# Output projection as six rounded products, scores by pairs of graphs, last store by halves

### What does this kernel compute?

```python
# x: (64, 128, 256), adj: (64, 128, 128) bool; HEADS = 8, HEAD_DIM = 32, D_FF = 1024
nx = _layernorm(x, ln1_g, ln1_b)
q, k, v = ((nx @ W + b).reshape(B, S, HEADS, HEAD_DIM) for W, b in ((Wq, bq), (Wk, bk), (Wv, bv)))
scores = jnp.einsum('bqhd,bkhd->bhqk', q, k) / np.sqrt(HEAD_DIM)
scores = jnp.where(adj_mask[:, None, :, :], scores, NEG)
attn = jax.nn.softmax(scores, axis=-1)
out = jnp.einsum('bhqk,bkhd->bqhd', attn, v).reshape(B, S, H) @ Wo + bo
x = x + out
nx = _layernorm(x, ln2_g, ln2_b)
return x + jax.nn.gelu(nx @ W1 + b1, approximate=False) @ W2 + b2
```

### What does the change do?

- The output projection of a graph is made of six fp32r products (`oT_hi` by `wo_hi` and `wo_lo`, and `oT_lo` by `wo_hi`, for each half of the contraction) in place of two fp32 products. VectorE writes `oT_hi`; GpSimd makes the same product in full precision, `oT`, and subtracts to get `oT_lo`. ScalarE rounds `wo_hi`, GpSimd makes `wo_lo`.
- Scores are computed for both graphs of a pair at once and fill the four banks whole; the next pair's scores wait for all 16 heads of the pair before.
- For the last graph, the last two of eight parts of the down product go by halves of 128 columns into two other banks. What stands before them is added first. Each half is stored on its own, the second by ScalarE's queue.
- The order of calls is new on all engines. Among others, queries and values of pair 1 and the scores of graph 1 come earlier, the load of the Gelu table comes before the outputs of pair 1's second transposes, and output projections come later.

```diff
-        s_ps = [bank[2 + j][:, 0:KT * S].rearrange("p (k t) -> p k t", k=KT) for j in range(HPT)]
+
+        s_ps = [bank[2 + j][:, :].rearrange("p (u k t) -> p u k t", u=2, k=KT) for j in range(HPT)]
         pt_ps = bank[6][:, :].rearrange("p (h q) -> p h q", h=HPT)
...
-                sp.wait_ge(y_out, g + 1)
-                sp.dma_start(out_graphs[:, g:g + 1, :], xs[:, g:g + 1, :]).then_inc(out_done, 16)
-            sp.wait_ge(out_done, 16 * (PAIRS + 1))
+            sp.wait_ge(y_out, G - 1)
+            sp.dma_start(out_graphs[:, G - 2:G - 1, :], xs[:, G - 2:G - 1, :]).then_inc(out_done, 16)
+            sp.wait_ge(y_half_out[0], 1)
+            sp.dma_start(out[G - 1, :, 0:P], xs[:, G - 1, 0:P]).then_inc(out_done, 16)
+            sp.wait_ge(out_done, 16 * (PAIRS + 2))
...
+            def out_weights_lo():
+                pool.wait_ge(wo_hi_done, 1)
+                nc.gpsimd.tensor_tensor(wo_lo[:, :, :], wo_sb[:, :, :], wo_hi[:, :, :].bitcast(FP32),
+                                        ALU.subtract).then_inc(wo_lo_done, 1)
+
+            def heads_scaled(g):
+                pool.wait_ge(o_out, g + 1)
+                pool.wait_ge(r_in[g % 2], 64 * (g // 2 + 1))
+                if g > 1:
+                    pool.wait_ge(o_lo_done, g - 1)
+                nc.gpsimd.tensor_tensor(oT[:, g % 2, :, :], o_sb[:, g % 2, :, :], r_cols[:, g % 2, :, :],
+                                        ALU.mult).then_inc(o_scaled, 1)
+
+            def heads_lower(g):
+                pool.wait_ge(o_scaled, g + 1)
+                pool.wait_ge(o_hi_done, g + 1)
+                if g > 1:
+                    pool.wait_ge(wo_mm, g - 1)
+                nc.gpsimd.tensor_tensor(oT_lo[:, g % 2, :, :], oT[:, g % 2, :, :], oT_hi[:, g % 2, :, :].bitcast(FP32),
+                                        ALU.subtract).then_inc(o_lo_done, 1)
+
...
+            def out_weights_hi():
+                act.wait_ge(wo_in, 16)
+                nc.scalar.activation(wo_hi[:, :, :], wo_sb[:, :, :], ACT.Copy).then_inc(wo_hi_done, 1)
+
+            def last_store():
+                act.wait_ge(y_half_out[1], 1)
+                act.dma_start(out[G - 1, :, P:H], xs[:, G - 1, P:H]).then_inc(out_done, 16)
...
-            def heads_scaled(g):
+            def heads_upper(g):
                 dve.wait_ge(o_out, g + 1)
                 dve.wait_ge(r_in[g % 2], 64 * (g // 2 + 1))
                 if g > 1:
                     dve.wait_ge(wo_mm, g - 1)
-                nc.vector.tensor_tensor(oT[:, g % 2, :, :], o_sb[:, g % 2, :, :], r_cols[:, g % 2, :, :],
-                                        ALU.mult).then_inc(o_scaled, 1)
+                    dve.wait_ge(o_lo_done, g - 1)
+                nc.vector.tensor_tensor(oT_hi[:, g % 2, :, :], o_sb[:, g % 2, :, :], r_cols[:, g % 2, :, :],
+                                        ALU.mult).then_inc(o_hi_done, 1)
 
...
+            def part_out():
+                dve.wait_ge(xb2_done, PAIRS)
+                dve.wait_ge(y_part, 1)
+                nc.vector.tensor_tensor(xs[:, G - 1, :], y_ps(PAIRS - 1, 1), xs[:, G - 1, :], ALU.add).then_inc(y_part_out, 1)
+
+            def last_outputs(c):
+                part = slice(c * P, (c + 1) * P)
+                dve.wait_ge(y_part_out, 1)
+                dve.wait_ge(y_last, c + 1)
+                nc.vector.tensor_tensor(xs[:, G - 1, part], bank[UP_BANKS[PAIRS - 1][c]][:, 0:P], xs[:, G - 1, part],
+                                        ALU.add).then_inc(y_half_out[c], 1)
...
             pair_stats(2)
+            upper_half(1)
             scores_out(0, 0)
-            upper_half(1)
             scores_out(0, 1)
+            scores_out(1, 0)
+            scores_out(1, 1)
             values_out(0)
             variances(2)
+            mlp_upper(0)
             reciprocals(0)
-            mlp_upper(0)
-            scores_out(1, 0)
+            pair_stats(3)
+            variances(3)
             pair_norm(2)
-            mlp_upper(1)
-            scores_out(1, 1)
-            mlp_upper(2)
             weights_out(0)
+            scores_out(2, 0)
+            values_out(1)
             upper_half(2)
-            values_out(1)
-            pair_stats(3)
-            scores_out(2, 0)
             reciprocals(1)
             scores_out(2, 1)
+            pair_norm(3)
+            mlp_upper(1)
             weights_out(1)
-            variances(3)
-            heads_scaled(0)
+            mlp_upper(2)
             mlp_upper(3)
             mlp_upper(4)
+            mlp_upper(5)
+            heads_upper(0)
+            scores_out(3, 0)
             reciprocals(2)
-            scores_out(3, 0)
             scores_out(3, 1)
+            values_out(2)
+            weights_out(2)
             residual(0)
...
-            def scores(g, ks=range(KT)):
-                i, toks = g // 2, slice(g % 2 * S, g % 2 * S + S)
-                if g > 0:
-                    pe.wait_ge(z_done, HEADS * g)
+            def scores(i, ks=range(KT)):
+                if i > 0:
+                    pe.wait_ge(z_done, 2 * HEADS * i)
                 for k in ks:
                     pe.wait_ge(k_out, KT * i + k + 1)
-                    pe.wait_ge(q_out, KT * i + k + 1)
-                    for j in range(HPT):
-                        rows = slice(D * j, D * j + D)
-                        mm = nc.tensor.matmul(s_ps[j][:, k, :], q_sb[rows, i, k, toks],
-                                              k_sb[rows, i, k, toks], start=True, stop=True)
+                    pe.wait_ge(q_out, KT * i + (k + 1 if i > 0 else KT))
+                    for u in range(2):
+                        toks = slice(u * S, u * S + S)
+                        for j in range(HPT):
+                            rows = slice(D * j, D * j + D)
+                            mm = nc.tensor.matmul(s_ps[j][:, u, k, :], q_sb[rows, i, k, toks],
+                                                  k_sb[rows, i, k, toks], start=True, stop=True)
                     if k == KT - 1:
                         mm.then_inc(s_mm, 1)
 
...
-                pe.wait_ge(wo_in, 16)
-                pe.wait_ge(o_scaled, g + 1)
+                pe.wait_ge(wo_lo_done, 1)
+                pe.wait_ge(o_hi_done, g + 1)
                 if g < G - 1:
                     pe.wait_ge(o_out, g + 2)
                 else:
                     pe.wait_ge(x1_done, G - 1)
                 for k in range(KT):
-                    mm = nc.tensor.matmul(wo_ps, oT[:, g % 2, k, :], wo_sb[:, k, :], start=(k == 0), stop=(k == KT - 1))
+                    for w in (wo_hi, wo_lo):
+                        nc.tensor.matmul(wo_ps, oT_hi[:, g % 2, k, :], w[:, k, :],
+                                         start=(k == 0 and w is wo_hi), stop=False)
+                pe.wait_ge(o_lo_done, g + 1)
+                for k in range(KT):
+                    mm = nc.tensor.matmul(wo_ps, oT_lo[:, g % 2, k, :], wo_hi[:, k, :], start=False, stop=(k == KT - 1))
                 mm.then_inc(wo_mm, 1)
...
                     for u, (a, b) in enumerate(((h_hi, w2_hi), (h_hi, w2_lo), (h_lo, w2_hi))):
                         mm = nc.tensor.matmul(y_ps(i, j), a[:, n % HB, toks], b[:, f, :],
-                                              start=(f == 0 and u == 0), stop=(f == FT - 1 and u == 2))
-                    if f == FT - 1:
+                                              start=(f == 0 and u == 0),
+                                              stop=(f == (FT - 1 if 2 * i + j < G - 1 else FT - 3) and u == 2))
+                    if 2 * i + j == G - 1 and f == FT - 3:
+                        mm.then_inc(y_part, 1)
+                    elif f == FT - 1:
                         mm.then_inc(y_mm, 1)
                     elif j == 1:
+            def last_down(c):
+
+                part = slice(c * P, (c + 1) * P)
+                for f in (FT - 2, FT - 1):
+                    n = FT * (PAIRS - 1) + f
+                    pe.wait_ge(h_lo_done, n + 1)
+                    pe.wait_ge(mlp_lo_done, CHUNKS + f * CHUNKS // FT + 1)
+                    for u, (a, b) in enumerate(((h_hi, w2_hi), (h_hi, w2_lo), (h_lo, w2_hi))):
+                        mm = nc.tensor.matmul(bank[UP_BANKS[PAIRS - 1][c]][:, 0:P], a[:, n % HB, S:T2], b[:, f, part],
+                                              start=(f == FT - 2 and u == 0), stop=(f == FT - 1 and u == 2))
+                mm.then_inc(y_last, 1)
 
...
             scores(0, [1])
             values(0)
             second_keys()
+            queries(1)
             weights_transposed(0, 0)
+            values(1)
+            weights_transposed(0, 1)
             scores(1)
-            queries(1)
-            weights_transposed(0, 1)
             transposed(2)
-            values(1)
-            scores(2)
             weighted_values(0)
             weights_transposed(1, 0)
+            weights_transposed(1, 1)
             keys(2)
-            weights_transposed(1, 1)
             queries(2)
+            weights_transposed(2, 0)
```

(168 more changed lines are left out.)

75 lines of the change are left out of this document (38 added, 37 removed).

### What did one profiled run look like?

One profiled execution on the slowest core, in us unless ns is written; L12 is line 12 of the kernel. 1 busy time (PEld: TensorE's weight loads), 2 busy tenths in 40 slices (PEclk: granted clock), 3 DMA queues, 4 the chain that ended last, 5 costly groups with the idle time before them and its releaser, 6 DMA issues.

```text
span 108.3 us, 2906 instructions; the slowest of 8 cores (105.5 to 108.3 us)
## 1 busy us (share of the span) xinstructions
PE 99.9 (92%) x938; PEld 92.1 (85%) x938; DVE 78.3 (72%) x307; ACT 75.4 (70%) x245; POOL 35.6 (33%) x41
## 2 busy tenths in 40 slices
PE   4997958969999999999999998999999999999990
PEld 4976847867978888989898986989999999999990
DVE  0489568399989999998999985698469883015711
ACT  3153739399989999999777159977497993069500
POOL 3017708005895574800263150002894000000000
PEclk9999999999999999999999999999999999999999
DMA  2998999921001010110020201000000202000032
GB/s 62 212 259 73 231 301 260 287 73 43 10 19 37 18 35 13 44 36 13 7 49 7 54 4 48 0 0 6 0 0 3 97 8 95 0 0 0 0 101 99
DMA packets 8559, 7.05 MB, mean 65 GB/s; under 512 B 1632, under 2 KB 8288, under 8 KB 8544
## 3 DMA queue, kind: packets, MB, share of 16 engines
q1 hardware_dynamic: 8128, 6.47, 22.8%
q10 hardware_dynamic: 416, 0.39, 1.7%
HBM read 5.78 MB, written 1.08 MB: 63 GB/s over the span
## 4 chain that ended last, share of the span: by engine, by line
PE 72%; DMA 14%; SPq 5%; ACT 2%; DVE 2%; issue 2%; DVEq 0%
PE bank L1075 21%; PE bank L1056 19%; DMA mlp_raw<-in_w 14%; PE bank L988 6%; PE bank L1015 6%; PE bank L1003 4%; PE bank L893 4%; PE bank L921 4%; PE bank L974 4%; PE bank L927 2%; PE bank L1028 2%; SPq L252 1%; ACT L536 1%; PE bank L911 1%; SPq L249 1%
## 5 line engine op out<-in xcount | busy, mean ns | idle before, releaser
L443 ACT ACTIVATE pw<-pw,min_z 128x128 f32<-128x128 f32 x64 | 25.0, 395 | 3.5 <-DVE min_z L640 3.5
L730 DVE TENSOR_TENSOR h_lo<-h_sb,h_hi 128x256 fp32r<-128x256 f32 x32 | 15.0, 482 | 13.4 <-ACT h_sb L482 13.4
L1056 PE MATMUL bank<-n_hi,mlp_hi 128*128 128x256 f32 x64 | 18.8, 294 | 0.0
L1075 PE MATMUL bank<-mlp_hi,h_hi 128*128 128x256 f32 x64 | 18.0, 281 | 0.1
L1056 PE MATMUL bank<-n_lo,mlp_hi 128*128 128x256 f32 x64 | 18.0, 282 | 0.0
L1056 PE MATMUL bank<-n_hi,mlp_lo 128*128 128x256 f32 x64 | 18.0, 282 | 0.0
L1075 PE MATMUL bank<-mlp_hi,h_lo 128*128 128x256 f32 x64 | 17.9, 280 | 0.0
L1075 PE MATMUL bank<-mlp_lo,h_hi 128*128 128x256 f32 x64 | 17.9, 280 | 0.0
L640 DVE CUSTOM_DVE_ANT_0 pw<-bank,mask_add 128x128 f32<-128x128 f32 x64 | 14.5, 286 | 1.0 <-PE bank L974 0.4
L342 POOL TENSOR_TENSOR mlp_lo<-mlp_raw,mlp_hi 128x512 fp32r<-128x512 f32 x8 | 11.0, 1384 | 5.2 <-DVE mlp_hi L685 5.2
L1056 PEld LDWEIGHTS bank<-n_hi,mlp_hi 128*128 128x128 f32 x64 | 12.1, 189 | 0.4 <-issue 0.2
(11 more groups left out here) (82 smaller groups left out, 234.9 us busy)
## 6 DMA issues: line engine op xcount, KB each, us to landing
mlp_raw<-in_w SPq DMA_DIRECT2D x2, 1024.0 KB, 14.1
r_cols<-r_dram SPq DMA_DIRECT2D x32, 32.0 KB, 1.8
xs<-in_x SPq DMA_DIRECT2D x3, 256.0 KB, 9.8
out<-xs SPq DMA_DIRECT2D x3, 256.0 KB, 2.2
r_dram<-r_blocks SPq DMA_DIRECT2D x32, 1.0 KB
qkv_raw<-in_wk ACTq DMA_DIRECT2D x1, 256.0 KB, 4.8
qkv_raw<-in_wq SPq DMA_DIRECT2D x1, 256.0 KB, 5.5
qkv_raw<-in_wv SPq DMA_DIRECT2D x1, 256.0 KB, 6.7
```

The lines of the kernel that those rows point to most:

```text
L443: nc.scalar.activation(pw[:, u, h, :], pw[:, u, h, :], ACT.Exp, bias=min_z[:, u, h:h + 1], scale=-1.0, accum_out=sums[:, g, h:h + 1]).then ...
L730: nc.vector.tensor_tensor(h_lo[:, n % HB, :], h_sb[:, n % 2, :], h_hi[:, n % HB, :].bitcast(FP32), ALU.subtract).then_inc(h_lo_done, 1)
L1056: mm = nc.tensor.matmul(up_ps(i, f), a[:, k, outs], b[:, i % 2, k, :], start=(n == 0), stop=(n == len(terms) - 1))
L1075: mm = nc.tensor.matmul(y_ps(i, j), a[:, n % HB, toks], b[:, f, :], start=(f == 0 and u == 0), stop=(f == FT - 1 and u == 2))
```

### How fast was the old version?

| | |
|---|---|
| three runs | 108.45, 110.43, 110.32 us; median 110.32 |
| profiled execution | 110.12 us, span of its slowest core (core 3) 108.3 us |
| spans of the eight cores | 105.5 to 108.3 us |
| granted TensorE clock | 0.984 to 1.000 by core |
| busy, us | PE 99.9, DVE 78.3, ACT 75.4, POOL 35.6 |
| PE busy by window | 0 to 24 us: 18.92 of 24; 24 to 60: 36.00 of 36; 60 to 80: 19.24 of 20; 80 to 100: 20.00 of 20 |
| 128 KB stores at the end | 1.7 us from issue to landing (median of two) |

### Did it help?

Run time went up by 1.3%.

| | before | changed |
|---|---|---|
| median of six runs | 110.10 us | 111.38 us |
| ratio changed to before | | 1.0127, 95% interval 1.0067 to 1.0188 |
| span of the profiled execution by core | 105.5 to 108.3 us, median 106.3 | 106.6 to 109.5 us, median 107.0 |
| end of the last matmul by core | 102.9 to 105.7 us, median 103.6 | 104.2 to 107.1 us, median 104.6 |

The change made the kernel slower, by about 1.3%. A second measurement, on another occasion, gave 1.0033 (0.9993 to 1.0074): 110.86 us against 110.77. Both say that nothing was gained. In some executions the cores of one die ran slower at a lower granted clock; the ratios are taken without these executions, the medians in us over all of them.

What follows compares the result with a forecast made beforehand. TensorE was taken to bound the kernel from about 23 us to the end. Projection, start and Gelu table gain, end and waits lose: 110.3 - 1.2 - 1.4 - 0.5 + 0.2 + 0.5 = 107.9 us, range 105.4 to 110.1.

Steps and rivals of the forecast that it cites:

- Six products save 0.15 us a graph: Output projection: six fp32r products take about 0.71 us against 0.86, 1.2 us less for eight graphs.
- The start gains 1.4 us: Around 21 us: the new order gives VectorE and TensorE work ahead of their waits, 1.4 us gained.
- The Gelu table ahead gives about half a microsecond: Between 60 and 80 us: the earlier table removes perhaps half of the 0.76 us that TensorE idles.
- Net 0.2 us lost at the end: Last graph: half-wide addition and store save perhaps 0.3 us, twelve 128-column products may cost 0.5.
- 0.5 us for new waits: Allowance of 0.5 us lost to GpSimd latency, TensorE running less far ahead, and nearly full ScalarE and VectorE.
- The rival: Half the eight projections wait 1.4 us each behind GpSimd's queue: 5.6 us more, 113.5 us; slower by over 2%: 0.07.
- Scores by pairs: Scores of both graphs together let TensorE run less far ahead; counted within the 0.5 us taken off for waits.

### Why was the prediction wrong?

It forecast 107.9 us, from 110.3, and the kernel took 111.38 us. The main cause: by the prices of the chain TensorE's work is 1.4 us shorter, but between 24 and 60 us it stands idle 2.2 us where it had no idle time before (core 6 of both). 2.0 us of that are two waits for ScalarE's copies. The new orders make them: with two stretches of the old orders put back both waits were gone. Less work for an engine didn't remove them. With the sums of the exponentials left out ScalarE had 5.6 us less to do, and with GpSimd's two new operations cut to a sixteenth of their columns GpSimd had 8.9 us less to do (49.2 to 40.3 us); both times the two waits stayed at 0.9 to 1.0 us each, and the last matmul moved by 0.4 us. Yet the two waits are not the whole cause: with the stretches put back the last matmul came only 0.4 us earlier, and TensorE was still idle for 1.5 us in other places. What brings the idle time back is open.

Step by step:

- *Six products save 0.15 us a graph.* Right as a price: 0.72 us against 0.86 in the chain of work, 0.14 us a graph. Where an operand came late it was not reached, as with 0.51 us in place of 0.23 for the last two products of one graph, which waited for GpSimd's lower part. TensorE's busy time from 24 us on fell by only 0.6 us in all (78.1 to 77.5 us, core 6).
- *The start gains 1.4 us.* This step was wrong, and its fault is in the reading. The waits of 1.87, 1.83 and 0.91 us around 21 us (VectorE for the feed-forward weights, ScalarE for VectorE, TensorE for a norm) were read from the page's core, the slowest one, whose weights had come late. In core 6 of the kernel before, the wait for the same weights was short, and in no core but the slowest did it exceed 0.9 us:

```profile
DVE mlp_hi L685 <- DMA mlp_raw<-in_w: 0.3, 1, 0.3
```

  On that core TensorE was busy 9.62 of the 10 us from 14 to 24, so there was at most 0.4 us to gain, and 0.37 us were gained (9.99 us busy after). One core's late load can't be taken as the pace of all cores. Since the slowest core sets the time, an order that bears a late load better could still be worth something: beside each other on one chip the slowest core's span was 2.8 us above the shortest before (108.4 and 105.6 us) and 2.0 us in the changed kernel (108.5 and 106.55). Whether the new start is what narrowed it, no run shows.
- *The Gelu table ahead gives about half a microsecond.* The table load moved from 61.0 to 54.5 us and was off the path, and between 60 and 80 us TensorE stood 0.50 us in place of 0.76 (core 6). Gained: hardly 0.3 us.
- *Net 0.2 us lost at the end.* Near: with the last product and store whole again in the changed kernel, the last matmul of core 3 ended 0.6 us earlier and its span was 0.4 us shorter. A product of 128 columns took 0.108 us, one of 256 columns 0.119 us, so half the columns save almost nothing. The Trainium skill ("TensorE: Matmul & The Clock Gate", § Back-to-back issue gap) gives about 81 ns for 128 columns and says that the spacing is set by both the weight load and the matmul. The trace agrees that the columns alone don't set it. Its figure for these fp32r products, 108 ns, is higher than the page's, and the measurement decides.
- *0.5 us for new waits.* This was the term that was mis-sized most: 2.2 us came between 24 and 60 us. The prediction put the risk on GpSimd's queue, which was not where they lay. No wait of TensorE for GpSimd's lower part exceeded 0.3 us in core 6 of the changed kernel. The rival was not empty, though: with the two stretches put back and three more calls moved, one such wait was 1.17 us.
- *Scores by pairs* were counted only as a risk. They saved work, 0.22 us a pair, for 32 products at once run denser (1.10 us) than two times 16 (1.32 us).

Why could the waits not simply be moved away? With two stretches of the old orders put back the time was 1.0048 of the kernel before, and an undisturbed core's span was 0.3 us shorter than in the changed kernel. With three more calls moved on top of that it was 1.0148. Between 14 and 48 us VectorE was busy 31.9 of 34 us before and after the change, and the change takes nothing from it. That VectorE, together with the chains of hand-overs between engines, keeps a saving of TensorE from reaching the end is the likely reading. It was only argued: no run gave VectorE less to do than in the kernel before.

The second obstacle was shown. Some VectorE operations on SBUF stand while a GpSimd operation runs, and which operations meet depends on the orders. With the products in the old orders VectorE was busy 82.2 us in place of 78.3 with the same list, and the kernel took 1.0195 of the time before; with GpSimd's part cut short VectorE was back at 79.1 us, at a ratio of 1.0103, and the shortest core's span fell from 107.9 to 106.2 us (105.5 before). So 1.7 us of that loss was this obstacle; the other 0.7 us are open. The new orders avoid nearly all of this: VectorE was busy 78.6 us in them, and with the fp32 projection put back into them the meetings returned (83.0 us) and the ratio was 1.0375. So the six products do better in the new orders, and the new orders with the six products. What they gain together is lost again: in idle time, 2.2 us of it between 24 and 60 us, in steps that run longer behind a late operand, and in the half-wide products (0.4 us of the span). These parts were read off the traces and don't add up exactly.

How large the loss is depends on the core. An undisturbed core lost 1.1 us on both occasions. The slowest core, which sets the time, lost 1.3% on one and 0.3% on the other, with intervals that overlap.

### What carries over to other kernels?

When three engines are each busy over nine tenths of a stage, a saving on one of them is worth nothing until the chain between them is followed: for each wait, ask what stands between the two steps of the waiting engine and whether it waits on a load or on a place in a list. Read a stretch from several cores before pricing it, for the slowest core's waits may be its own bad luck with a load. When the time is that of the slowest of several cores, look at the span of the shortest one too: here it told a loss of 1.1 us from nothing where the time itself could not. And before work is given to GpSimd, look at which VectorE operations will run beside it.

### What did the runs show of the hardware that was not expected?

- A VectorE operation on SBUF that met a GpSimd operation was held until GpSimd's end. The one of 1.08 us in place of 0.42 ended 0.28 us after the GpSimd operation, and so did every 256-column `h_lo` that was held in the same trace; held `nx` operations, 0.41 us alone, ended 0.15 us after it, and held `n_lo` of 512 columns, 0.69 us alone, 0.55 us after it (core 3 of the kernel with the products in the old orders). With the two stretches put back and three more calls moved the means were 1038 in place of 692 ns and 730 in place of 421 ns. The Trainium skill ("GPSIMD Engine Reference", § 1. Specifications) says that GpSimd's SBUF interfaces are shared with VectorE, with contention for VectorE instructions in a 2-port perf mode or with two SBUF inputs. The trace agrees: casts and operations of two SBUF tensors were stretched. Two kinds kept their time. The 128x128 reduction of scores, which reads PSUM, took 284 to 286 ns in the kernel before, in the changed one, and in that with the products in the old orders; a norm's statistics, which read one SBUF tensor, took 0.41 us inside a GpSimd operation of 1.27 us.
- Leaving out the sums made an exponential cheaper, 5.6 us over 64, or 0.09 us each, and an undisturbed core gained only about 0.3 us by it.
- The same program lost 1.3% on one occasion and 0.3% on another, while its shortest core lost 1.1 us on both. The spans of its eight cores differed by 2.9 us in one execution. In that execution the slowest core had a granted clock of 0.60 between 12 and 16 us, that is between its two levels of 1.2 and 2.4 GHz, after TensorE had been busy only 2.28 of the 4 us before.
